# Second mixture of a fused decoder: two-word tickets, multiplied results, addition in memory

## The chip, the cores and the metric

The kernel runs on one core of a Trainium2 chip. The metric is the device time of one execution in microseconds (us); the median of three runs is shown. Engines are named as in the profile: PE is the matrix engine and PEld its weight loads, DVE the vector engine, ACT the scalar engine, POOL the GpSimd engine, and SP the engine that here only issues DMAs.

## The reference, cut to what matters

The program is a decoder of two layers on 128 sequences of 64 tokens, 8192 rows of 128 numbers in all. Only the last step and the attention ahead of it bear on this change: a mixture of 8 experts, each with room for 512 rows, of which each row picks two.

```python
logits = relu(x @ rw1 + rb1) @ rw2 + rb2
vals, ids = top_k(logits, K)                       # K = 2
probs = softmax(vals, axis=-1)                     # two shares per row
pos_tok = ...                                      # place of the pick in its expert's list
keep = pos_tok < CAP                               # CAP = 512
disp = zeros((E, CAP, C)).at[ids_f, pos_c].add(xr * keep[:, None])
h = relu(einsum('enc,ech->enh', disp, ew1) + eb1[:, None, :])
eo = einsum('enh,ehc->enc', h, ew2) + eb2[:, None, :]
y = eo[ids_f, pos_c] * (probs_f * keep)[:, None]
x = layernorm(x + y.reshape(B, T, K, C).sum(axis=2))
```

## The kernel before

The program runs in stages, each a block with its own semaphores, and all engines meet between blocks. Three stages matter, and in each the rows go in 16 groups of 512 (`GC` = 4 tiles of 128 columns, `TG` = 4), in two lanes j = 0 and 1.

**The attention stage** (`cross_attention`, called with `strided=False`) also routes. A round takes the two lanes of one group pair. PE turns x, projects, weights and scores; DVE does softmax, sums and the router's choice (`Router.choose`, `Router.assign`, L1495 and L1552). For each group `assign` gives each pick a place in its expert's list, copies four plus four row numbers into a ticket (L1599) and turns the places into indices (L1600, semaphore `placed`). POOL then sends the tickets (`Router.send`, L1614): one indirect DMA for each pick and tile, 128 of them, each writing one 4-byte number per row into the table `second_in` in memory. PE waits for `placed` before it starts the next output (the row of the bias, L121), since the ranks lie in the same PSUM bank. SP loads x and the context for a later round (L912, L914), clears `returned` (L894, two rows for each row of x, 512 KB per group, 16 DMAs) and writes x to `row_table` (L901, 256 KB per group).

**The experts' stage** (`capped_experts`) takes the 8 experts in four rounds of two. SP fetches the list of row numbers and the weights. DVE turns the numbers into rows of x and rows of `returned` (a second pick goes 8192 rows further down). POOL fetches four tiles of 128 rows for each expert (L2430) and, when ACT has copied the result out of PSUM (L2502), gives the four tiles back to their rows in `returned` (L2438). PE transposes (L2462), does the first product (L2470) and the second (L2478, L2480). POOL's order is fetches 0, 1; then fetches 2, 3 and give-backs 0, 1; fetches 4, 5 and give-backs 2, 3; fetches 6, 7 and give-backs 4, 5; and give-backs 6, 7. An expert's DVE and ACT work waits (`stored`) until the give-back of the expert two before it in the same lane has landed.

**The last norm** (`last_norm`) loads both rows for a group (L2582, 512 KB), copies the group's shares (L2621), adds x and the two multiplied rows in eight DVE instructions (L2631), and normalises: statistics and their combination on DVE (L198 to L214), a power and a product on POOL (L259, L262), scaling on ACT (L244), and a store of 256 KB by ACT's DMA queue (L2608). SP's next load waits for the sums (`used`), and each lane has one row buffer.

Of the kernel before, what the change touches and what calls it, by code (L numbers as in the profile page):

```python
# [22 lines left out]
D = 128  # L23
# [100 lines left out]
def load_constants(core, tickets):  # L124
# [4 lines left out]
    with ExitStack() as st:  # L129
        nobody = core.sb("nobody", [P, max(t.shape[0] for t in tickets) // P], I32, st)  # L130
        rest = [core.sb(f"row_rest{i}", [1, n], F32, st) for i in range(3)]
        term = [core.sb(f"row_term{i}", [1, n], BF16, st) for i in range(3)]
        with nc.Block() as block:
            @block.sync
            def _(sp):
# [5 lines left out]
                for t in tickets:  # L141
                    sp.dma_start(t.rearrange("(p r) d -> p (r d)", p=P), nobody[:, 0:t.shape[0] // P]).then_inc(emptied, 16)
# [654 lines left out]
def cross_attention(core, name, stream, strided, router=None, dispatched=None, row_table=None, returned=None):  # L797
# [25 lines left out]
    with st:  # L823
# [27 lines left out]
        else:  # L851
            router.open(st)
            norm = [Norm(core, n + f"norm{j}", st, 1e-5, scalar=True) for j in range(2)]
            kept, tabled, zeros_ready, cleared = sem("kept"), sem("tabled"), sem("zeros_ready"), sem("cleared")
            zeros = sb("zeros", [P, GC])
# [19 lines left out]
        with nc.Block() as block:  # L875
            @block.sync
            def _(sp):
# [12 lines left out]
                def clear_returned(G):  # L890
                    rows = returned.rearrange("(i p r) d -> i p (r d)", p=P, i=NG)
                    for j in range(2):
                        to = rows[bass.ds(2 * G + j, 1), :, :].rearrange("i p (r c) -> p (i r) c", c=GC)
                        sp.dma_start(to, zeros[:, :].unsqueeze(1).to_broadcast([P, 2, GC])).then_inc(cleared, 16)  # L894

                def table_rows(G):
                    for j in range(2):
                        g = 2 * G + j
                        at = g * GC if isinstance(g, int) else sp.snap(g * GC)
                        sp.wait_ge(kept, g + 1)  # L900
                        sp.dma_start(row_table.rearrange("(p n) d -> p (n d)", p=P)[:, bass.ds(at, GC)],  # L901
                                     stream[:, bass.ds(at, GC)]).then_inc(tabled, 16)

                if not strided:
                    sp.wait_ge(zeros_ready, 1)
                    clear_returned(0)

                def load(G):
# [6 lines left out]
                    if not strided:  # L915
                        clear_returned(G)
# [6 lines left out]
                if not strided:  # L923
                    table_rows(NG // 2 - 2)
                    table_rows(NG // 2 - 1)
                    sp.wait_ge(tabled, 16 * NG)
                    sp.wait_ge(cleared, 16 * NG)
# [272 lines left out]
            def _(dve):  # L1200
# [110 lines left out]
                if not strided:  # L1311
                    dve.tensor_copy(bias_all[:, :], core.col("x_bv").to_broadcast([P, P])).then_inc(bias_spread, 1)
                    dve.memset(zeros[:, :], 0.0).then_inc(zeros_ready, 1)
# [32 lines left out]
class Router:  # L1346
# [17 lines left out]
    def open(self, stack):  # L1364
# [9 lines left out]
        else:  # L1374
            self.rows = [[sb(f"rows{q}{j}", [P, GC]) for j in range(2)] for q in range(2)]
            self.ticket = [[sb(f"ticket{q}{j}", [P, 2 * TG], I32) for j in range(2)] for q in range(2)]
# [175 lines left out]
    def assign(self, dve, G, q, bank):  # L1552
# [34 lines left out]
        for j in range(2):  # L1587
# [10 lines left out]
            else:  # L1598
                dve.tensor_copy(self.ticket[q][j][:, :], self.numbers[:, bass.ds(g, 1), :].rearrange("p g c -> p (g c)"))  # L1599
            dve.tensor_scalar(self.index[q][j][:, :, :], place, float(E * self.region), None, ALU.add).then_inc(self.placed, 1)  # L1600

    def send(self, pool, g, q, j, array, picks=(0, 1)):
# [8 lines left out]
        for k in picks:  # L1611
            for t in range(TG):
                what = self.sent_rows[k][q][j][:, t, :] if self.carry else self.ticket[q][j][:, k * TG + t:k * TG + t + 1]
# [204 lines left out]


def share_plan(core, name, stack):  # L1820

    return {"share": core.sb(name + "share", [P, NG, 2, TG], F32, stack)}
# [542 lines left out]
def capped_experts(core, name, router, plan, second_in, row_table, returned):  # L2365
# [9 lines left out]
    with st:  # L2375
# [8 lines left out]
        e2, total, keep = sb("e2", [P, NG, TG]), sb("total", [P, NG, TG]), sb("keep", [P, NG, 2, TG])  # L2384
        ids, ids_f, second = sb("ids", [P, E, TG], I32), sb("ids_f", [P, E, TG]), sb("second", [P, E, TG])
        rows_f = sb("rows_f", [P, E, TG])
        row_of = [sb(f"row_of{j}", [P, TG], I32) for j in range(2)]
        back_to = [sb(f"back_to{j}", [P, TG], I32) for j in range(2)]
        ids_loaded, ids_ready, listed, fetching = sem("ids_loaded"), sem("ids_ready"), sem("listed"), sem("fetching")
# [6 lines left out]
        e_ready, step = sem("e_ready"), sem("step")  # L2396
# [6 lines left out]
        with nc.Block() as block:  # L2403
            @block.sync
            def _(sp):
# [13 lines left out]
                sp.dma_start(ids[:, :, :], second_in.rearrange("(e p t) d -> p e (t d)", p=P, t=TG)).then_inc(ids_loaded, 16)  # L2419
# [3 lines left out]
            def _(pool):  # L2423
# [10 lines left out]
                def give_back(e, j):  # L2434
                    pool.wait_ge(y_ready, e + 1)
                    pool.sem_inc(fetching, 1)
                    for t in range(TG):
# [3 lines left out]
                                                oob_is_err=False).then_inc(stored[j], 16)  # L2441
# [4 lines left out]
                with pool.Fori(1, E // 2) as G:  # L2446
                    for j in range(2):
                        fetch(2 * G + j, j)
                    for j in range(2):
                        give_back(2 * G + j - 2, j)  # L2450
                for j in range(2):
                    give_back(E - 2 + j, j)
# [33 lines left out]
            def _(act):  # L2486
                def body(G):
# [9 lines left out]
                    for j in range(2):  # L2497
# [10 lines left out]
            def _(dve):  # L2508
                def row_list(e, j):
                    dve.tensor_copy(row_of[j][:, :], rows_f[:, bass.ds(e, 1), :].rearrange("p e t -> p (e t)")).then_inc(listed, 1)  # L2510

                def body(G, last=False):
                    for j in range(2):
# [3 lines left out]
                        dve.tensor_copy(back_to[j][:, :], ids_f[:, bass.ds(e, 1), :].rearrange("p e t -> p (e t)"))  # L2517
# [9 lines left out]
                for j in range(2):  # L2527
# [3 lines left out]
                dve.tensor_copy(ids_f[:, :, :], ids[:, :, :]).then_inc(ids_ready, 1)  # L2531
                dve.wait_ge(ids_ready, 1)
                dve.tensor_scalar(second[:, :, :], ids_f[:, :, :], float(B * S), float(B * S), ALU.is_ge, ALU.mult)\
                   .then_inc(ids_ready, 1)
                dve.wait_ge(ids_ready, 2)
                dve.tensor_tensor(rows_f[:, :, :], ids_f[:, :, :], second[:, :, :], ALU.subtract).then_inc(ids_ready, 1)
# [229 lines left out]
```

## Time and profile before

| what | us |
|---|---|
| median of 3 runs (2369.77 to 2374.33) | 2369.89 |
| the profiled execution | 2369.71 |
| its span, first to last instruction | 2367.5 |
| attention stage with routing, from 1887.4 to 2174.6 | 287.2 |
| experts' stage, from 2174.6 to 2285.9 | 111.3 |
| last norm, from 2285.9 to 2367.5 | 81.6 |

The span is that of the one profiled execution; 2.2 us of its own time lie around it. The stage limits are the first instructions of each block in the timeline. In the timeline a row gives the start, the length, the engine, the line, the operation with the tiles that it writes and reads, and in brackets how long the engine had been idle and which instruction or DMA ended that.

### The profile page before, as it was taken

How to read it: one execution, taken by the hardware profiler on the slowest of the kernel's cores; microseconds unless marked ns; L12 is line 12 of the kernel's file. 1: busy time of each engine (PE TensorE's matmuls, PEld its weight loads, DVE VectorE, ACT ScalarE, POOL GpSimd, SP SyncE). 2: the span in 40 equal slices, each digit the busy share in tenths (PEclk: the TensorE clock that was granted, in tenths of full speed). 3: DMA queues.
4: the chain of work that ended last, by engine and by line, in shares of the span. 5: the costliest groups of instructions: out<-in, count | busy, mean ns of one | idle time of the engine just before them, and what ended most of it. 6: DMA issues, size and time to landing. Idle time of an engine off the chain costs nothing. (4 is left out here: it accounts for less than half of the span.)

```text
span 2367.5 us, 45696 instructions
## 1 busy us (share of the span) xinstructions
PE 1848.2 (78%) x15381; PEld 1368.2 (58%) x15381; DVE 1283.8 (54%) x4209; ACT 1008.0 (43%) x1768; POOL 632.1 (27%) x708
## 2 busy tenths in 40 slices
PE   6999997899999698677732999999576388872930
PEld 3777675577777577455432999999443244430620
DVE  4666665566666697456552333333388554541138
ACT  2555453465555244443420222222387455551213
POOL 0000000000000011166552333333222125665632
PEclk9999998999999798877766999999777689985975
DMA  3111110111110220111103666666311034211235
GB/s 131 42 29 38 31 31 26 51 45 49 44 33 17 70 75 21 41 51 50 39 32 112 193 189 191 190 194 189 102 54 36 25 105 99 87 43 32 69 92 155
DMA packets 157280, 183.54 MB, mean 78 GB/s; under 512 B 59897, under 2 KB 90213, under 8 KB 156922
## 3 DMA queue, kind: packets, MB, share of 16 engines
q1 hardware_dynamic: 140028, 157.87, 22.8%
q0 software_dynamic: 14848, 20.19, 2.7%
q10 hardware_dynamic: 2304, 4.20, 0.5%
q8 instruction: 56, 0.92, 0.2%
q14 instruction: 44, 0.36, 0.1%
HBM read 112.70 MB, written 37.98 MB: 64 GB/s over the span
## 5 line engine op out<-in xcount | busy, mean ns | idle before, releaser
L1983 POOL DMA_INDIRECT first_out<-gated_y,gated_xs x144 | 139.8, 971 | 281.6 <-DVE gated_y L2087 257.5
L2076 DVE TENSOR_TENSOR gated_hT<-psum,gated_gate 128x512 f32<-128x512 f32 x144 | 99.7, 692 | 207.0 <-PE psum L2019 207.0
L1614 POOL DMA_INDIRECT first_in<-first_rows,first_index x128 | 129.1, 1009 | 104.6 <-DVE first_index L1600 64.4
L1614 POOL DMA_INDIRECT second_in<-second_ticket,second_index x128 | 125.3, 979 | 106.1 <-DVE second_index L1600 65.9
L2019 PE MATMUL psum<-gated_xT,gated_wg 128*128 128x256 f32 x576 | 149.0, 381 | 2.0 <-DMA gated_wu<-in_e_wu 2.0
L2019 PE MATMUL psum<-gated_xT,gated_wu 128*128 128x256 f32 x576 | 148.6, 381 | 0.0
L2031 PEld LDWEIGHTS psum<-gated_wd,gated_hT 128*128 128x128 f32 x1152 | 139.9, 192 | 4.9 <-DVE gated_hT L2076 1.3
L2031 PE MATMUL psum<-gated_wd,gated_hT 128*128 128x128 f32 x1152 | 140.3, 275 | 0.9 <-DVE gated_hT L2076 0.9
L2061 ACT ACTIVATE gated_gate<-psum 128x512 f32<-128x512 f32 x144 | 86.0, 597 | 124.4 <-PE psum L2019 124.4
L259 POOL TENSOR_TENSOR rotary_norm_rstd<-rotary_norm_var,half 128x4 f32<-128x4 f32 x16 | 16.2, 1010 | 386.2 <-DVE rotary_norm_var L214 386.2
L2019 PEld LDWEIGHTS psum<-gated_xT,gated_wu 128*128 128x128 f32 x576 | 110.0, 191 | 15.2
L2052 ACT ACTIVATE gated_xT<-psum 128x256 f32<-128x256 f32 x72 | 27.6, 383 | 200.8 <-PE psum L2006 200.8
L2019 PEld LDWEIGHTS psum<-gated_xT,gated_wg 128*128 128x128 f32 x576 | 104.2, 191 | 13.5 <-issue 2.3
L259 POOL TENSOR_TENSOR self_norm_rstd<-self_norm_var,half 128x4 f32<-128x4 f32 x16 | 16.1, 1007 | 355.0 <-DVE self_norm_var L214 355.0
L702 DVE TENSOR_REDUCE self_negmax<-psum 128x16 bf16<-128x1024 f32 x64 | 78.2, 1223 | 46.8 <-PE psum L506 46.7
L702 DVE TENSOR_REDUCE rotary_negmax<-psum 128x16 bf16<-128x1024 f32 x64 | 78.1, 1221 | 33.4 <-PE psum L506 33.4
L624 ACT ACTIVATE rotary_probT<-psum 128x1024 f32<-128x1024 f32 x64 | 65.5, 1023 | 44.9 <-PE psum L524 44.9
L624 ACT ACTIVATE self_probT<-psum 128x1024 f32<-128x1024 f32 x64 | 65.5, 1023 | 36.1 <-PE psum L524 36.1
L501 PE MATMUL psum<-rotary_kbd,rotary_qT 64*128 64x256 f32 x512 | 73.5, 406 | 8.2 <-DMA rotary_qT<-rotary_q_flat 4.8
L501 PE MATMUL psum<-self_kbd,self_qT 64*128 64x256 f32 x512 | 73.5, 406 | 8.0 <-DMA self_qT<-self_q_flat 5.6
L631 ACT ACTIVATE self_prob<-psum 128x1024 f32<-128x1024 f32 x64 | 65.5, 1024 | 32.2 <-PE psum L515 32.2
L631 ACT ACTIVATE rotary_prob<-psum 128x1024 f32<-128x1024 f32 x64 | 65.6, 1025 | 31.7 <-PE psum L515 31.7
(420 smaller groups left out, 4576.6 us busy)
## 6 DMA issues: line engine op xcount, KB each, us to landing
gated_wg<-in_e_wg SPq DMA_DIRECT2D x72, 256.0 KB, 3.1
gated_wu<-in_e_wu SPq DMA_DIRECT2D x72, 256.0 KB, 3.5
gated_wd<-in_e_wd SPq DMA_DIRECT2D x72, 256.0 KB, 2.9
gated_xs<-first_in SPq DMA_DIRECT2D x72, 130.0 KB, 2.4
recurrence_picks_rows<-first_out SPq DMA_DIRECT2D x16, 512.0 KB, 3.8
returned<-context_zeros SPq DMA_DIRECT2D x16, 512.0 KB, 5.8
last_rows<-returned SPq DMA_DIRECT2D x16, 512.0 KB, 4.4
strided_cT<-in_ctx_last SPq DMA_DIRECT2D x16, 320.0 KB, 3.3
```

The costliest lines, as they stand in the source:

```text
L259: pool.tensor_tensor(self.rstd[:, :], self.var[:, :], self.core.half[:, :], ALU.pow).then_inc(self.rstd_ready, 1)
L501: pe.matmul(buf[:, m, c * half:(c + 1) * half], qT[j][rows, c, p, :, :].rearrange("p b s -> p (b s)"), kbd[j][rows, c, p, :, :].rearrange( ...
L624: act.activation(probT[(u - 1) % 2][:, :, :].rearrange("p h q -> p (h q)"), pt_bank.rearrange("p m c -> p (m c)"), ACT.Copy).then_inc(prob ...
L631: act.activation(prob[u % 2][:, :], buffer("score", u).rearrange("p m c -> p (m c)"), ACT.Exp)\
L702: dve.tensor_reduce(negmax[u % 2][:, :], buffer("score", u).rearrange("p m (h k) -> p (m h) k", k=S), AX.X, ALU.max, negate=True).then_inc ...
L1614: pool.indirect_dma_start(array, bass.IndirectOffsetOnAxis(ap=self.index[q][j][:, k, t:t + 1].bitcast(U32), axis=0), what, None, **bounds) ...
L1983: pool.indirect_dma_start(returned, bass.IndirectOffsetOnAxis(ap=xs[u][:, t, D:D + 1].bitcast(U32), axis=0), y[u % 2][:, t, :], None, boun ...
L2019: r = pe.matmul(bank[:, k * BLOCK:(k + 1) * BLOCK], w[:, col:col + P], xT[u % 2][:, :], start=True, stop=True, skip_group_check=True)
L2031: r = pe.matmul(out_bank[t], hT[u % 2][:, k, t * P:(t + 1) * P], wd[i][:, k, :], start=k == 0, stop=k == HB - 1)
L2052: act.activation(xT[u % 2][:, :], x_bank, ACT.Copy).then_inc(x_copied, 1)
L2061: act.activation(gate[m][:, :], gate_bank(m), ACT.Silu).then_inc(gate_ready, 1)
L2076: dve.tensor_tensor(hT[u % 2][:, 2 * m:2 * m + 2, :].rearrange("p k q -> p (k q)"), up_bank(m), gate[m][:, :], ALU.mult).then_inc(h_ready, 1)
```

## The change

The ticket becomes two 32-bit words: the row number, and the difference between the score of this pick and the score of the other one. `second_in` gets two columns. The experts' stage loads both columns as `listing`; a sigmoid of the second is the row's share. ACT multiplies each row of the result by its share on the way out of PSUM, in four instructions of 128 columns. `returned` shrinks to one row for each row of x; the attention stage no longer clears it but writes x into it, beside `row_table`. POOL's give-backs add to it (`compute_op=ALU.add`), and, since two experts may add to the same row, each waits until all four DMAs of the expert before it have landed. The last norm loads one row set straight into `total` and starts with the statistics; its next load waits until ACT has read the buffer.

```diff
 class Router
-    self.ticket = ... sb(f"ticket{q}{j}", [P, 2 * TG], I32) ...
+    self.ticket = ... sb(f"ticket{q}{j}", [P, 2, TG, 2]) ...
-    dve.tensor_copy(self.ticket[q][j][:, :], self.numbers[:, bass.ds(g, 1), :].rearrange("p g c -> p (g c)"))
+    for k in range(2):
+        dve.tensor_copy(self.ticket[q][j][:, k, :, 0].bitcast(I32), numbers)
+        dve.tensor_tensor(self.ticket[q][j][:, k, :, 1], self.high[j][:, k, :], self.high[j][:, 1 - k, :], ALU.subtract)
 cross_attention, sync
-    clear_returned(G)          # 512 KB of zeros per group
+    for rows in (row_table, returned):
+        sp.dma_start(rows...[:, bass.ds(at, GC)], stream[:, bass.ds(at, GC)]).then_inc(tabled, 16)
 capped_experts, gpsimd
-    def give_back(e, j):
-        pool.wait_ge(y_ready, e + 1)
+    def give_back(G, j):
+        if j:
+            pool.wait_ge(stored[0], 16 * TG * (G + 1))
+        elif again(G):
+            pool.wait_ge(stored[1], 16 * TG * G)
+        pool.wait_ge(y_ready, 2 * G + j + 1)
...
-            oob_is_err=False).then_inc(stored[j], 16)
+            oob_is_err=False, compute_op=ALU.add).then_inc(stored[j], 16)
 capped_experts, scalar
-    act.activation(y[j][:, :], bank(j, 1), ACT.Copy).then_inc(y_ready, 1)
+    for t in range(TG):
+        i = act.activation(y[j][:, at], bank(j, 1)[:, at], ACT.Copy, scale=share_of[j][:, t:t + 1])
+    i.then_inc(y_ready, 1)
-    act.activation(e2[:, :, :], router.lead[:, :, :], ACT.Exp).then_inc(e_ready, 1)
+    act.wait_ge(ids_loaded, 16)
+    act.activation(share[:, :, :], listing[:, :, :, 1], ACT.Sigmoid).then_inc(share_ready, 1)
 capped_experts, vector
+    dve.tensor_copy(share_of[j][:, :], share[:, bass.ds(e, 1), :]...).then_inc(shared, 1)
-    (three instructions that split the list into rows, seven that make the shares)
 last_norm, sync and vector
-    sp.wait_ge(used, g - 1)
-    sp.dma_start(rows[j][:, :, :], by_pick[:, :, bass.ds(at, GC)]).then_inc(loaded[j], 16)
+    sp.wait_ge(norm[j].applied, G)
+    sp.dma_start(total[j][:, :], rows[:, bass.ds(at, GC)]).then_inc(loaded[j], 16)
-    (the copy of the shares and eight scalar_tensor_tensor for each group)
     norm[j].on_vector_first(dve, G, total[j])
```

On DVE, at the end of `assign` in the attention stage, one lane reads as follows before; `second_place` is the place, `second_index` what PE and POOL wait for.

```order
L1591 SCALAR_TENSOR_TENSOR second_place<-second_which,second_count 128x8
L1593 REGISTER_ALU
L1599 REGISTER_ALU
L1599 COPY second_ticket<-second_numbers 128x8
L1600 TENSOR_SCALAR second_index<-second_place 128x8
```

The same place now:

```order
L1577 SCALAR_TENSOR_TENSOR second_place<-second_which,second_count 128x8
L1579 REGISTER_ALU
L1587 REGISTER_ALU
L1587 COPY second_ticket<-second_numbers 128x4
L1588 TENSOR_TENSOR second_ticket<-second_high 128x4
L1587 COPY second_ticket<-second_numbers 128x4
L1588 TENSOR_TENSOR second_ticket<-second_high 128x4
L1589 TENSOR_SCALAR second_index<-second_place 128x8
```

Four short instructions stand ahead of the index in place of one.

On POOL, the experts' stage reads as follows before; `capped_xs` are fetches, `returned` give-backs, and the rows between the two L2446 ISA and COMPARE_AND_BRANCH are a loop of three turns.

```order
L2430 DMA capped_xs<-row_table,capped_row_of 128x128 x8
L2446 UNCONDITIONAL_BRANCH
L2446 ISA
L2427 REGISTER_ALU
L2430 DMA capped_xs<-row_table,capped_row_of 128x128 x4
L2425 REGISTER_ALU
L2430 DMA capped_xs<-row_table,capped_row_of 128x128 x4
L2438 DMA returned<-capped_y,capped_back_to 16384x128 x8
L2446 REGISTER_ALU
L2446 COMPARE_AND_BRANCH
```

And now, the loop having two turns:

```order
L2414 DMA capped_xs<-row_table,capped_row_of 128x128 x16
L2426 DMA returned<-capped_y,capped_back_to 8192x128 x8
L2438 UNCONDITIONAL_BRANCH
L2438 ISA
L2411 REGISTER_ALU
L2414 DMA capped_xs<-row_table,capped_row_of 128x128 x4
L2409 REGISTER_ALU
L2414 DMA capped_xs<-row_table,capped_row_of 128x128 x4
L2422 ISA
L2423 ISA
L2426 DMA returned<-capped_y,capped_back_to 8192x128 x4
L2420 REGISTER_ALU
```

The order of fetches and give-backs is the one of before with its first turn written out; what is new are the waits (L2420, L2422) that split the eight give-backs of a turn into four and four.

## Rows read from the trace of the kernel before

**Rows 1.** The stages: length, busy PE, PEld, DVE, ACT, POOL, clock, DMA share, GB/s
```profile
1887.40:2174.60 287.20, 203.35 (x1493) 110.97 (x1493) 123.47 (x673) 135.04 (x257) 144.81 (x160) 0.83 0.27 76
2174.60:2285.90 111.30, 82.26 (x416) 57.04 (x416) 15.91 (x43) 20.45 (x33) 63.35 (x64) 0.87 0.23 67
2285.90:2367.50 81.60, 0.00 (x0) 0.00 (x0) 64.27 (x304) 26.34 (x64) 20.56 (x32) 0.50 0.53 154
```
**Rows 2.** Waits in the attention stage: us in total, times, longest
```profile
PE psum L121 <- DVE second_index L1600: 17.8, 7, 2.8
```
**Rows 3.** Timeline of the attention stage, end of one round's routing
```profile
2117.92 0.17 DVE L1599 COPY second_ticket<-second_numbers 128x8 int32<-128x8 int32 x1
2118.00 0.17 DVE L1600 TENSOR_SCALAR second_index<-second_place 128x8 int32<-128x8 f32 x1
...
2118.31 0.58 PE L121 MATMUL psum<-rows,ones_b 128*128 128x256 bf16 x2 [2.79 <-DVE second_index L1600]
```
**Rows 4.** Timeline, start of the experts' stage, the row list on DVE
```profile
2176.86 0.18 DVE L2531 CAST capped_ids_f<-capped_ids 128x32 f32<-128x32 int32 x1 [1.00 <-DMA capped_ids<-second_in]
...
2177.51 0.24 DVE L2510 CAST capped_row_of<-capped_rows_f 128x4 int32<-128x4 f32 x2
```
**Rows 5.** Timeline of the experts' stage, POOL's DMAs and DVE waiting for their landing
```profile
2198.21 0.99 POOL L2430 DMA_INDIRECT capped_xs<-row_table,capped_row_of  x1 [9.44 <-DVE capped_row_of L2510]
...
2208.60 1.03 POOL L2438 DMA_INDIRECT returned<-capped_y,capped_back_to  x1 [0.30 <-issue]
...
2212.51 0.97 POOL L2438 DMA_INDIRECT returned<-capped_y,capped_back_to  x1 [0.30 <-ACT capped_y L2502]
...
2216.01 0.17 DVE L2517 CAST capped_back_to<-capped_ids_f 128x4 int32 x1 [15.32 <-DMA returned<-capped_y,capped_back_to]
...
2217.61 0.97 POOL L2438 DMA_INDIRECT returned<-capped_y,capped_back_to  x1 [0.30 <-issue]
...
2221.75 0.18 DVE L2517 CAST capped_back_to<-capped_ids_f 128x4 int32 x1 [3.67 <-DMA returned<-capped_y,capped_back_to]
...
2223.20 0.16 DVE L2510 CAST capped_row_of<-capped_rows_f 128x4 int32 x1
...
2259.30 0.98 POOL L2438 DMA_INDIRECT returned<-capped_y,capped_back_to  x1 [0.30 <-issue]
...
2261.57 0.17 DVE L2517 CAST capped_back_to<-capped_ids_f 128x4 int32<-128x4 f32 x1 [3.00 <-DMA returned<-capped_y,capped_back_to]
```
**Rows 6.** Timeline of the experts' stage, its last round
```profile
2253.61 7.13 PE L2470 MATMUL psum<-capped_xT,capped_w 128*128 128x512 f32 x16 [0.33 <-ACT capped_xT L2490]
...
2266.66 0.60 ACT L2502 ACTIVATE capped_y<-psum 128x512 f32<-128x512 f32 x1 [6.92 <-PE psum L2480]
...
2272.59 0.60 ACT L2502 ACTIVATE capped_y<-psum 128x512 f32<-128x512 f32 x1 [5.33 <-PE psum L2480]
...
2274.06 0.97 POOL L2438 DMA_INDIRECT returned<-capped_y,capped_back_to  x1 [1.12 <-ACT capped_y L2502]
```
**Rows 7.** Timeline of the last norm, two rounds' first sums, and the last group
```profile
2298.74 1.14 DVE L2631 SCALAR_TENSOR_TENSOR last_total<-last_rows,last_factor,X 128x128 f32<-128x128 f32 x4 [0.26 <-DVE last_factor L2621]
...
2307.87 1.14 DVE L2631 SCALAR_TENSOR_TENSOR last_total<-last_rows,last_factor,X 128x128 f32<-128x128 f32 x4 [0.26 <-DVE last_factor L2621]
...
2360.08 0.87 DVE L198 BATCH_NORM_STATS2 last_norm_stats<-last_total 128x6 f32<-128x128 f32 x4
...
2363.23 1.65 ACT L244 ACTIVATE last_y<-last_total,last_norm_offset,last_norm_rstd 128x128 f32<-128x128 f32 x4 [2.62 <-POOL last_norm_offset L262]
```
**Rows 8.** DMA issues: out<-in, queue, count, KB each, median us from issue to landing
```profile
last_rows<-returned SPq DMA_DIRECT2D x16, 512.0 KB, 4.4
...
rotary_xs<-in_x SPq DMA_DIRECT2D x16, 256.0 KB, 2.9
...
capped_xs<-row_table,capped_row_of POOLq DMA_INDIRECT x32, 2.6
...
ffn_w<-in_f_w SPq DMA_DIRECT2D x2, 256.0 KB, 2.6
```

More of the change, by code:

```diff
@@ L889, in _ @@
                     router.on_sync(sp)
[L890 to L894, printed above, removed]
                 def table_rows(G):
@@ L1375, in open @@
             self.rows = [[sb(f"rows{q}{j}", [P, GC]) for j in range(2)] for q in range(2)]
-            self.ticket = [[sb(f"ticket{q}{j}", [P, 2 * TG], I32) for j in range(2)] for q in range(2)]
+            self.ticket = [[sb(f"ticket{q}{j}", [P, 2, TG, 2]) for j in range(2)] for q in range(2)]
         self.rT = [sb(f"rT{j}", [P, GC]) for j in range(2)]
@@ L2383, in capped_experts @@
         y = [sb(f"y{j}", [P, GC]) for j in range(2)]
-        e2, total, keep = sb("e2", [P, NG, TG]), sb("total", [P, NG, TG]), sb("keep", [P, NG, 2, TG])
-        ids, ids_f, second = sb("ids", [P, E, TG], I32), sb("ids_f", [P, E, TG]), sb("second", [P, E, TG])
-        rows_f = sb("rows_f", [P, E, TG])
+        listing, share = sb("listing", [P, E, TG, 2]), sb("share", [P, E, TG])
+        share_of = [sb(f"share_of{j}", [P, TG]) for j in range(2)]
         row_of = [sb(f"row_of{j}", [P, TG], I32) for j in range(2)]
         back_to = [sb(f"back_to{j}", [P, TG], I32) for j in range(2)]
-        ids_loaded, ids_ready, listed, fetching = sem("ids_loaded"), sem("ids_ready"), sem("listed"), sem("fetching")
+        ids_loaded, share_ready, listed, fetching = sem("ids_loaded"), sem("share_ready"), sem("listed"), sem("fetching")
+        shared = sem("shared")
         blank = sem("blank")
@@ L2445, in _ @@
                     fetch(j, j)
-                with pool.Fori(1, E // 2) as G:
+                for j in range(2):
+                    fetch(2 + j, j)
+                for j in range(2):
+                    give_back(0, j)
+                with pool.Fori(2, E // 2) as G:
                     for j in range(2):
@@ L2554, in _, with last_norm @@
                 body(E // 2 - 1, last=True)
-def last_norm(core, name, plan, returned, out):
+def last_norm(core, name, returned, out):
     nc = core.nc
@@ L2563, in last_norm @@
     with st:
-        rows = [sb(f"rows{j}", [P, 2, GC]) for j in range(2)]
-        factor = [sb(f"factor{j}", [P, 2, TG]) for j in range(2)]
         total = [sb(f"total{j}", [P, GC]) for j in range(2)]
@@ L2570, in last_norm @@
         stored = [sem(f"stored{j}") for j in range(2)]
-        first, half, used = sem("first"), sem("half"), sem("used")
-        by_pick = returned.rearrange("(k p n) d -> p k (n d)", k=2, p=P)
+        rows = returned.rearrange("(p n) d -> p (n d)", p=P)
         with nc.Block() as block:
@@ L2617, in body @@
                     for j in range(2):
-                        g = 2 * G + j
-                        if again(G):
-                            dve.wait_ge(norm[j].applied, G)
-                        dve.tensor_copy(factor[j][:, :, :], plan["share"][:, bass.ds(g, 1), :, :].rearrange("p g k t -> p (g k) t"))\
-                           .then_inc(first, 1)
-                        dve.wait_ge(first, g + 1)
-                        dve.wait_ge(loaded[j], 16 * (G + 1))
-                        for k in range(2):
-                            if k:
-                                dve.wait_ge(half, g + 1)
-                            for t in range(TG):
-                                at = slice(t * D, (t + 1) * D)
-                                other = total[j][:, at] if k else core.X[:, bass.ds(g * GC + t * D, D)]
-                                i = dve.scalar_tensor_tensor(total[j][:, at], rows[j][:, k, at], factor[j][:, k, t:t + 1],
-                                                             other, ALU.mult, ALU.add)
-                            i.then_inc(used if k else half, 1)
-                        dve.wait_ge(used, g + 1)
+                        dve.wait_ge(loaded[j], 16 * (G + 1))
                         norm[j].on_vector_first(dve, G, total[j])
```

71 lines of the change are left out of this document (25 added, 46 removed).

## The prediction

> **What bounds the kernel now.** The change touches the last 480 us. I first split these with the table of busy time by stage [rows 1]. The attention stage is 287 us with no engine full, so it is a chain of waits; the experts' stage is 111 us with PE busy for 82 and POOL for 63; the last norm is 82 us with DVE busy for 64. An average hides what ends each, so I then read the waits and the timeline.
>
> In the attention stage PE waits for the ticket's index in 7 of 8 rounds, 17.8 us in all [rows 2]; DVE's instructions ahead of that index are therefore on the path. In the experts' stage the products of a round take PE 2272.59 - 2253.61 = 19.0 us [rows 6], and with the turning some 20.3; PE fills the round, and POOL does too: eight fetches take 2208.60 - 2198.21 = 10.4 us, and four give-backs 3 x 1.27 + 0.97 = 4.8 us, so 10.4 + 2 x 5.1 = 20.6 us [rows 5]. Anything POOL must wait for there lengthens the round. In the last norm a round of two groups takes 2307.87 - 2298.74 = 9.13 us, nearly all of it DVE [rows 7].
>
> **Attention stage: about +1.9 us.** Four short DVE instructions replace one ahead of the index, three more. Such instructions start 0.08 us apart (2117.92 and 2118.00 [rows 3]), so the first lane's index comes 0.24 us later. PE starts 0.14 us after it [rows 3], so this goes through, 7 times on PE and once at the end, where POOL's last 16 sends wait for it: 8 x 0.24 = 1.9 us. The second lane's later index falls into DVE's idle time while PE works. At least nothing comes of it, at most (0.17 us each, not overlapped) 4.1 us. A ticket of 8 bytes needs the same 128 DMAs on POOL; I give that nothing. The zeros (16 DMAs of 512 KB) go and 16 DMAs of 256 KB come on SP, at a time when SP waits for PE and ACT anyway: nothing either, and if their absence relieves the loads of x it is a small gain.
>
> **Experts' stage: about +9.6 us.** (a) The row list loses three dependent DVE steps: 2177.51 - 2176.86 = 0.65 us earlier [rows 4], and POOL with it. The sigmoid and a table load on ACT lie beside the first fetches, 5 us for four. (b) ACT's copy grows from one instruction of 0.60 us [rows 6] to four of 128 columns, 1.65 us as in the last norm [rows 7], +1.05 us for each expert. (c) The new wait: a give-back starts only when the one before it has landed. Behind it on POOL stand the next fetches, and behind these PE.
>
> The landing L, from the end of POOL's fourth instruction to the engine that waits for it, was 2.5, 3.2 and 1.3 us for plain writes [rows 5]; these are three of six such waits, and I take 2.2. An adding write is not in this trace. It cannot land sooner than a plain one, as it writes as well; from above I add a whole read, the gather's landing after POOL's instruction, 2.6 - 1.0 = 1.6 us [rows 8], which gives 3.8. The two share their start and their signal, so I take half of it, **L = 3.0**, and keep 2.2 and 3.8 for the range. From a result's end to POOL's start takes 0.9 us (2273.19 to 2274.06 [rows 6]); I use that after each landing.
>
> Now the schedule. The first give-back starts 0.65 us earlier, at 2207.95 [rows 5]. A turn of POOL is 4.8 + L + 0.9 + 4.8 + 0.3 + 10.4 = 21.2 + L. One thing more: the second fetch waits for a row list that DVE writes after its own wait for the landing. From the landing to the list's end DVE needs 2223.36 - 2221.75 = 1.6 us [rows 5], and one more short copy now; with POOL's 0.9 that is 2.65 us, against 5.5 us of POOL's own work from the last give-back on. It decides from L = 2.85 up and adds L - 2.85. At L = 3.0 a turn is 24.35 us, two of them 48.7. Then the last round: either PE decides (fetch lands 1.3 us after the give-back starts, 0.65 us turning and copying, 13.05 us of products [rows 6], 1.65 us ACT, 0.9 us: 17.5 us) or POOL (2 x (4.8 + L + 0.9) = 17.4 us): 17.5. Then 4.8 + L + 0.9 = 8.7 to the last give-back, 4.8 for it, and L = 3.0. Sum: 2290.65. Before, POOL ended at 2274.06 + 4.8 = 2278.85 [rows 6], with a landing of 2.2 at 2281.05. So +9.6 us; the same sum is +6.1 at L = 2.2 and +15.9 at L = 3.8. ACT's extra microsecond is inside the 17.5 and otherwise covered by POOL; without the landing waits it would cost 4 x 1.05 us by itself, through PE and the end.
>
> **Last norm: about -12.1 us.** The eight products (1.14 us for four [rows 7]) and the copy of the shares with its waits (0.4) leave DVE; a group then costs it 4.57 - 2 x 1.14 - 0.4 = 1.85 us, 3.7 for a round. DVE is no longer the bound. With one buffer for each lane, what bounds next is a lane's own circle: load, statistics, POOL, ACT, next load. From statistics to ACT's end is 2363.23 + 1.65 - 2360.08 = 4.80 us [rows 7]; SP's start and DVE's wake are some 0.25; the load lies between. Loads of 256 KB from memory landed in 2.6 and 2.9 us in earlier stages, and 512 KB here, beside the stores, in 4.4 [rows 8]. I take 3.1, nearest to the load of the same size and count (2.9), with a little for the stores. Circle: 8.15 us against 9.13. The stage: 3.2 (first load) + 1.85 (second lane) + 4.8 + 7 x 8.15 + 2.6 (last store, 2364.9 to 2367.5) = 69.5 us against 81.6. The ends are 2.6 (-16.1) and 4.4 (-1.7).
>
> Here the row and a rule part. The row for 512 KB says 4.4 us. The Trainium skill (DMA: Bandwidth & Descriptors, Anatomy of one DMA) fits 2.0 us plus bytes at 436 GB/s, for DMAs that GpSimd issues. An estimate by that page is 3.2 us for 512 KB, which this trace does not bear out, and 2.6 us for 256 KB; by it the stage would gain 16.1 us and the total come out 4 us lower.
>
> **Sum.** 1.9 + 9.6 - 12.1 = -0.6 us on the profiled execution's own 2369.71: **2369.1 us**, level with the median of the runs, 2369.89. About 0.2% (4.7 us) is what a measurement of this kernel can tell from no change; so the forecast is no change, because a gain at the end is paid for in the experts' stage. Its own range is 2365 to 2374.
>
> **The rivals.**
> - **A, faster.** The adding write lands like a plain one (+6.1) and the shorter load in 2.6 us (-16.1): -8.1, 2361.6 us. For it: a landing of 1.3 us exists [rows 5], and a load of 2.6 [rows 8]. Against: stores run beside every load.
> - **B, slower: the old sum is read in series.** To add, the DMA engines read the result and the old row, then write. If the two readings go through the same queue one after the other, the landing doubles, L = 4.4 in place of 2.2, eight times on POOL's path. By the schedule above that is +20.7, in all +10.5: 2380.2 us. It decides from about L = 3.7, where the total passes +4.7. For it: every give-back waits now. Against: 64 KB in each DMA is little for 16 engines. The Trainium skill (Collectives: The Full Stack, The bandwidth ceiling) says that an add in a DMA costs two source reads on one ring and so half the rate; no row here shows it.
> - **C, slower: POOL itself takes longer** to issue an adding DMA, say 1.3 us for 0.97. A give-back then takes 6.1 us, a turn 2.6 more; the parts grow by 5.2 + 2.5 + 1.3 + 1.3: 2379.4 us. Against: gathers and scatters alike take 0.97 to 1.03 [rows 5].
> - **D, the last norm does not do what the edit says**: its loads still land in 4.4 us, because the stores and not the bytes set that. Circle 9.45, -1.7: 2379.5 us.
>
> **How the numbers follow.** Forecast 0.38, A 0.27, B 0.21, C 0.09, D 0.05. So faster 0.27, same 0.38, slower 0.35. The range reaches to A and B, a little beyond: 2360 to 2383; some 8 in 100 lie below and 12 above, where C and B meet, or where PE's clock falls in its new gaps (0.87 in the stage now [rows 1]).
>
> **What would show it.** In the experts' stage: 23 to 26 us between the starts of the first give-backs of two turns, POOL idle before every second group of four with a DMA as its releaser, and PE waiting for fetched rows. L is read there directly. In the last norm: DVE idle with the load as releaser, a round near 8.2 us, loads near 3.1. In the attention stage: the index 0.24 us later, no other change. The prediction is wrong if L is above 3.7 or below 2.2, if the adding DMAs are longer on POOL, if the norm's round is not between 7.6 and 9.1 us, or if the attention stage moves by more than 4 us.

## The result, and the profile after

The change makes the kernel slower: median 2391.14 us (2388.73 to 2393.58, four runs) for 2370.44 us beside it, ratio 1.0084 with a 95% interval of 1.0066 to 1.0101. No change was forecast, 2369.1 us, with a range from 2360 to 2383; the time lies outside it.

The profiled execution took 2393.01 us with a span of 2391.2. Busy time by stage, as in [rows 1]: the attention stage, the experts' stage and the last norm.

```profile
1891.80:2182.64 290.84, 205.94 (x1493) 112.17 (x1493) 126.20 (x720) 134.78 (x257) 144.70 (x160) 0.82 0.20 60
2182.64:2319.41 136.77, 97.17 (x416) 67.33 (x416) 14.99 (x42) 25.98 (x58) 81.88 (x64) 0.75 0.29 55
2319.41:2391.20 71.79, 0.00 (x0) 0.00 (x0) 25.40 (x160) 26.34 (x64) 19.31 (x32) 0.50 0.40 117
```

| stage | before | after | moved | forecast |
|---|---|---|---|---|
| attention | 287.2 | 290.8 | +3.6 | +1.9 |
| experts | 111.2 | 136.8 | +25.5 | +9.6 |
| last norm | 81.6 | 71.8 | -9.8 | -12.1 |

The sum is +19.3. The two spans differ by 23.7, because the attention stage began 4.4 us later here, ahead of anything that the change touches. Other profiles below, with the same code up to there, begin it between 1887.4 and 1893.2, so these 4.4 us are the spread of executions.

So the experts' stage is where the time went: POOL's busy time there rose from 63.4 to 81.9 us for the same 64 DMAs. One turn of POOL in the timeline, from the give-back of an even expert to that of the next:

```profile
2243.35 1.62 POOL L2426 DMA_INDIRECT returned<-capped_y,capped_back_to  x1 [0.30 <-issue]
...
2249.00 1.54 POOL L2426 DMA_INDIRECT returned<-capped_y,capped_back_to  x1 [0.30 <-issue]
2252.66 0.17 DVE L2516 COPY capped_back_to<-capped_listing 128x4 int32 x1 [16.43 <-DMA returned<-capped_y,capped_back_to]
2253.45 1.54 POOL L2426 DMA_INDIRECT returned<-capped_y,capped_back_to  x1 [2.90 <-DMA returned<-capped_y,capped_back_to]
...
2260.83 1.08 POOL L2414 DMA_INDIRECT capped_xs<-row_table,capped_row_of  x1 [0.30 <-issue]
...
2271.37 1.62 POOL L2426 DMA_INDIRECT returned<-capped_y,capped_back_to  x1 [0.30 <-issue]
```

Read the second column first: an adding give-back holds POOL for 1.54 to 1.62 us, where a plain one held it 0.97 to 1.03 [rows 5]. Then the brackets: the second four begin 2.90 us after the end of the first four, released by the DMA's landing. The turn is 7.2 + 2.9 + 7.1 + 0.3 + 10.2 + 0.3 = 28.0 us. The forecast had 4.8 + 3.9 + 4.8 + 0.3 + 10.4 = 24.2, and 0.15 more for the row list, so the wait came out a microsecond shorter and the eight issues 4.7 us longer.

The last round, which answers to [rows 6]:

```profile
2281.30 1.54 POOL L2426 DMA_INDIRECT returned<-capped_y,capped_back_to  x1 [2.75 <-DMA returned<-capped_y,capped_back_to]
...
2290.10 0.17 DVE L2516 COPY capped_back_to<-capped_listing 128x4 int32<-128x4 int32 x1 [8.15 <-DMA returned<-capped_y,capped_back_to]
...
2290.95 1.54 POOL L2426 DMA_INDIRECT returned<-capped_y,capped_back_to  x1 [2.57 <-DMA returned<-capped_y,capped_back_to]
2291.80 2.04 PE L2470 MATMUL psum<-capped_w,capped_h 128*128 128x128 f32 x8 [3.66 <-DVE capped_h L2521]
...
2302.78 1.14 ACT L2497 ACTIVATE capped_y<-psum,capped_share_of 128x128 f32<-128x128 f32 x4 [13.32 <-PE psum L2472]
2304.77 1.54 POOL L2426 DMA_INDIRECT returned<-capped_y,capped_back_to  x1 [6.74 <-ACT capped_y L2497]
```

DVE waits 8.15 us for a landing before it may overwrite the list of rows to give back to, and its half of the hidden layer stands behind that wait; PE's last second product waits for that half. It then runs eight matmuls in 2.04 us, where the same eight took 1.13 to 1.16 us ten microseconds earlier: the granted clock is 0.50 from 2291.8 to 2302.8, its lower level (1.2 GHz), and was 1.00 (2.4 GHz) from 2282.1 to 2288.1, before PE stood. POOL waits for its result, 6.74 us.

In the last norm, the first lane's statistics in two rounds that follow each other:

```profile
2330.23 0.87 DVE L198 BATCH_NORM_STATS2 last_norm_stats<-last_total 128x6 f32<-128x128 f32 x4 [4.75 <-DMA last_total<-returned]
...
2338.71 0.87 DVE L198 BATCH_NORM_STATS2 last_norm_stats<-last_total 128x6 f32<-128x128 f32 x4 [4.78 <-DMA last_total<-returned]
```

And its DMA issues (KB each, median us from issue to landing):

```profile
last_total<-returned SPq DMA_DIRECT2D x16, 256.0 KB, 3.4
out<-last_y ACTq DMA_DIRECT2D x16, 256.0 KB, 3.7
```

DVE now stands 4.8 us before each first lane, released by the load; a round is 8.48 us for 9.13 [rows 7].

### The profile page after: what moved, and what is told of

Read it like the earlier page. It is cut to its first block and busy times, and to the rows that moved or that the text cites. A ratio compares the mean times of both kernels' runs of the same rounds, so it can differ in the third digit from the quotient of the medians.

```text
span 2391.2 us, 45522 instructions
## 1 busy us (share of the span) xinstructions
PE 1872.5 (78%) x15381; PEld 1382.1 (58%) x15381; DVE 1246.2 (52%) x4111; ACT 1013.5 (42%) x1793; POOL 649.1 (27%) x708
## 5 line engine op out<-in xcount | busy, mean ns | idle before, releaser
L1695 PE MATMUL psum<-ffn_xT,ffn_w 128*128 128x512 f32 x128 | 73.9, 742 | 9.2 <-DVE ffn_res L1774 8.9
L631 ACT ACTIVATE self_prob<-psum 128x1024 f32<-128x1024 f32 x64 | 65.5, 1024 | 32.6 <-PE psum L515 32.6
```

What stands on the lines that cost most here:

```text
L631: act.activation(prob[u % 2][:, :], buffer("score", u).rearrange("p m c -> p (m c)"), ACT.Exp)\
L1695: pe.matmul(bank(j, BLOCKS[k]), w1[:, k * P:(k + 1) * P], xT[j][:, :], start=True, stop=True)\
```

## The experiments

Twelve kernels were run, each beside the kernel before, whose median was 2369.9 to 2371.8 us there; where an interval is given, it is that of the ratio to it. Stage lengths come from one profile each. In the diffs "-" is the changed kernel, unless the text says otherwise.

| kernel | attention | experts | last norm | median |
|---|---|---|---|---|
| before | 287.2 | 111.2 | 81.6 | 2370.4 |
| after | 290.8 | 136.8 | 71.8 | 2391.1 |
| plain_write | 290.8 | 119.3 | 72.0 | 2371.8 |
| unchained | 290.8 | 125.9 | 72.0 | 2380.0 |
| relu_first | 290.8 | 132.9 | 72.0 | 2387.1 |
| two_sets | 290.8 | 112.7 | 64.4 | 2356.5 |
| interleaved | 290.8 | 151.8 | 72.0 | 2404.3 |
| norm_four | 290.8 | 136.7 | 44.6 | 2362.9 |
| index_first | 290.4 | 136.9 | 72.1 | 2389.0 |
| four_copies | 294.8 | 110.8 | 82.3 | 2379.2 |
| before_four | 287.2 | 111.2 | 79.8 | 2369.0 |
| two_sets_four | 288.2 | 112.6 | 61.4 | 2352.2 |

**plain_write**

```diff
-  oob_is_err=False, compute_op=ALU.add).then_inc(stored[j], 16)
+  oob_is_err=False).then_inc(stored[j], 16)
```

> The changed kernel with its give-backs as plain writes instead of additions; every wait stays. The output is not the reference's: the last share written to a row replaces x and the other share. Theory 1 (POOL's issue of an adding DMA, 1.54 us for 0.97, is most of the loss): each DMA back to 0.97, a turn of POOL from 27.2 and 28.0 to about 23, the experts' stage from 136.8 to about 120, the total to about 2374. Theory 2 (the waits for landings, and what stands behind them, are most of it): the stage stays above 130, the total above 2384. A landing that is the same 1.75 us after POOL's instruction as with the addition says that adding costs nothing in the memory.

Ratio 0.9997 (0.9982 to 1.0011). The stage falls by 17.4 us. The give-backs by line, first here, then in the changed kernel (their duration in ns is min, median, max):

```profile
L2426 POOL DMA_INDIRECT returned<-capped_y,capped_back_to x32: 969/971/1027, 2211.8 to 2289.7; - x32
...
  DMA returned<-capped_y,capped_back_to: 9.9, 4
...
DMA to landing us min/median/max: 2.1/2.2/3.4
```
```profile
L2426 POOL DMA_INDIRECT returned<-capped_y,capped_back_to x32: 1538/1542/1623, 2216.1 to 2310.3; - x32
...
  DMA returned<-capped_y,capped_back_to: 10.3, 4
...
DMA to landing us min/median/max: 2.7/3.3/4.6
```

The addition alone is 0.57 us more on POOL for each DMA and 1.1 us more from issue to landing, so 0.5 us after the issue. The four waits for a landing are almost as long without it, 9.9 us for 10.3 (the first is longer there, 3.4 for 2.1, the other three shorter, 2.2 for 2.6 to 2.9). Theory 1 holds, but the last sentence of the expectation falls: the addition does cost something in the memory.

**unchained**

```diff
-  returned = nc.dram_tensor("returned", (B * S, D), ...)
+  returned = nc.dram_tensor("returned", (2 * B * S, D), ...)
-  if j:
-      pool.wait_ge(stored[0], 16 * TG * (G + 1))
-  elif again(G):
-      pool.wait_ge(stored[1], 16 * TG * G)
-  dve.tensor_copy(row_of[j][:, :], rows).then_inc(listed, 1)
+  dve.tensor_scalar(row_of[j][:, :], rows, B * S - 1, None, ALU.bitwise_and).then_inc(listed, 1)
```

> The changed kernel with the adding DMAs kept, but each pick has a row set of its own, so that no give-back has to wait for the landing of the one before it; the attention stage writes x to both sets, and the last norm loads the first set alone (the second picks are left out of the output). Theory 1 (issue): POOL is then full, a turn is 10.4 + 8 x 1.85 = 25.2 us, the stage about 127, the total about 2381 or a little more for the third write of x. Theory 2 (waits): the stage falls to 118 or less, the total to 2373 or less.

Ratio 1.0030 (1.0016 to 1.0044); the stage is 125.9, the turn 25.4 us (2211.80 to 2237.25 and 2262.69). This is near theory 1's numbers, 127 and 25.2. With two_sets below as the base (112.7, neither adding nor waiting), the additions alone cost 13.2 us, with POOL full, and the waits alone, in plain_write, 6.6. With the additions in place the waits cost more: 136.8 - 125.9 = 10.9.

**relu_first**

```diff
-  dve.wait_ge(stored[j], 16 * TG * G)
-  (copies into back_to and share_of)
   (wait for the weights, DVE's half of the hidden layer, the next row list)
+  dve.wait_ge(stored[j], 16 * TG * G)
+  (copies into back_to and share_of)
```

> The changed kernel, with DVE's half of the hidden layer and the next row list ahead of its wait for a landing, instead of behind it. If PE's late second product in the last round (3.66 us behind DVE, then at half clock) comes from that order, PE's wait goes, the last give-back starts when the landing of the one before it allows, 2298.0 + 2.6 = 2300.6 for 2304.8, and the stage gains 4 us; with row lists earlier perhaps 1 to 2 more. If the clock alone matters, or POOL's issue alone, no more than 1 us.

Ratio 1.0061 (1.0040 to 1.0082). The stage falls by 3.9 us, as expected of the order. The last give-back is now released by the landing ahead of it, not by ACT:

```profile
2287.32 1.54 POOL L2426 DMA_INDIRECT returned<-capped_y,capped_back_to  x1 [2.67 <-DMA returned<-capped_y,capped_back_to]
...
2297.12 1.54 POOL L2426 DMA_INDIRECT returned<-capped_y,capped_back_to  x1 [2.72 <-DMA returned<-capped_y,capped_back_to]
```

What is left, 132.9 - 112.7 = 20.2 us, is near the sum of the two single costs, 13.2 + 6.6 = 19.8; those two kernels were not run in this order, so the agreement is not a proof. PE was busy for 87.0 us in this stage and for 97.2 in the changed kernel, with the same 416 matmuls: in the last round the second product of the last expert runs without a wait and its eight matmuls take 1.16 us again, so its half clock belongs to the order of waits.

**two_sets**

```diff
-  (adding give-backs that wait for each other; x written to returned)
+  (plain writes to two row sets that are cleared, with no wait between them)
   last_norm, vector
+  dve.tensor_tensor(total[j][:, :], rows[j][:, 0, :], core.X[:, bass.ds(g * GC, GC)], ALU.add).then_inc(half, 1)
+  dve.wait_ge(half, g + 1)
+  dve.tensor_tensor(total[j][:, :], total[j][:, :], rows[j][:, 1, :], ALU.add).then_inc(used, 1)
```

> The changed kernel's tickets and multiplied results, but plain writes to two row sets that are cleared as in the kernel before, no waits between give-backs, and a last norm that adds x and both rows in two instructions of 512 columns. The experts' stage: 112 to 114 us, that of before plus ACT's 0.54 us an expert where it is not covered; if the multiplying on ACT is itself a large cost, over 116. The last norm: DVE has 1.85 + 2 x 0.65 = 3.15 us for a group, a lane's circle 1.3 + 4.8 + 0.3 = 6.4 us, so 8 x 6.4 + 9 = 60 us for 81.6, unless loads of 512 KB beside the stores cannot keep up, then 66 to 75. The total 2351, with slow loads up to 2364.

Ratio 0.9936 (0.9916 to 0.9956): faster than both kernels. The experts' stage is 1.5 us above that of before. This is the price of multiplying on ACT less what the earlier row list gives back: the first fetch starts 3.35 us into the stage for 3.96. The last norm is 64.4 and not 60, since its round is 6.95 us (DVE's first sums at 2316.05 and 2323.00) and not 6.4. Two instructions of 512 columns take 2 x 0.69 us where eight of 128 took 2.28.

**interleaved**

```diff
   for j in range(2):
       fetch(2 * G + j, j)
-  for j in range(2):
       give_back(G - 1, j)
```

> The changed kernel, computing the same, with POOL's order within a turn altered: fetch, give-back, fetch, give-back in place of two fetches and two give-backs. The landing that a give-back waits for then has four fetches, 5.2 us, to pass in. If the landing waits and POOL's longer issue add up, the waits (2.1 to 2.9 us, eight in all, six of them in turns) shrink to nothing in the turns, POOL is full at 25.2 us a turn, and the stage falls from 136.8 to about 128 (125.9 was the stage without any wait); the total to about 2382. The rival: a fetch that comes later keeps PE waiting as much as the wait did, and the stage stays above 133.

Ratio 1.0141 (1.0121 to 1.0161), the slowest in the table: the rival is right. The first give-back of a turn waits 4.6 us for ACT's result, and now the second fetch stands behind it; PE, which takes experts in pairs, waits for that fetch:

```profile
2226.62 1.12 PE L2452 MATMUL psum<-ident,capped_xs 128*128 128x128 f32 x4 [9.16 <-DMA capped_xs<-row_table,capped_row_of]
```

Here a wait on a queue is priced by what stands behind it, not by its length: hiding 2.9 us behind a fetch cost 15.

**norm_four** (four lanes, each with its buffers, in place of two in the last norm)

```diff
-  total = [sb(f"total{j}", [P, GC]) for j in range(2)]
+  total = [sb(f"total{j}", [P, GC]) for j in range(4)]
```

> The changed kernel with four lanes in the last norm in place of two, each with its own row buffer, so that a lane's circle (load, statistics, POOL, ACT, next load, 8.4 us) serves four groups and not two. If the circle with its load of 3.4 us bounds the stage, it falls from 71.8 to 16 x (1.9 to 2.5) + 9 = 40 to 49 us, the total to about 2366. If the loads and stores themselves are the bound (0.40 of the DMA engines are busy now), they get longer and the stage stays above 60.

Ratio 0.9969 (0.9960 to 0.9979). The stage falls to 44.6 us with loads of 3.6, so the circle with its load was the bound, as the forecast took it to be.

**before_four** (the same four lanes in the kernel before)

> The kernel before with four lanes in the last norm. DVE has 64.3 us of work there and was taken as the bound, so a lane more should give only what DVE idled: the stage goes from 81.6 to 72 to 74 us. If the lane's circle had been the bound it falls below 65. It also says what of the gain of the four lanes is due to the loads of one row set: the changed kernel fell by 27 us with them.

Ratio 0.9991 (0.9982 to 1.0001). The stage falls by 1.9 us alone: there DVE is the bound, and more so than its 64.0 us of busy time say. From its first sum at 2291.90 to its last instruction's end at 2361.86 it is busy for 63.9 of 70.0 us; the other 6.1 are small gaps between its instructions, 2.2 of them twelve waits for its own copy of the shares. The expected 72 to 74 left those gaps out and was wrong.

**index_first**

```diff
+  dve.tensor_scalar(self.index[q][j][:, :, :], place, float(E * self.region), None, ALU.add).then_inc(self.placed, 1)
   (the four ticket instructions)
-  dve.tensor_scalar(self.index[q][j][:, :, :], place, float(E * self.region), None, ALU.add).then_inc(self.placed, 1)
+  (then_inc(self.ticketed, 1) on the last of them; POOL waits for that)
```

> The changed kernel with the index ahead of the four ticket instructions on DVE, and a semaphore of its own for the tickets, which POOL alone waits for. If the attention stage's 3.6 us (287.2 before, 290.8 in five profiles) come from PE's wait for the index, they go, and a little more, as the one ticket copy of the kernel before goes from PE's path too: the stage is 286 to 287, the total 4 lower than the changed kernel, 2387. If they come from the sends of 8-byte tickets or from the writes of x, the stage stays at 290.8.

Ratio 1.0081 (1.0064 to 1.0098), and the stage at 290.4: the expectation falls. PE's waits in this stage, of the changed kernel and of this one:

```profile
PE psum L121 <- DVE second_index L1589: 18.9, 7, 2.8
```
```profile
PE psum L121 <- DVE second_index L1585: 16.6, 7, 2.4
```

The wait did shrink by 2.3 us, and PE's busy time for the same 1493 matmuls rose from 205.9 to 206.9, so most came back elsewhere on the path; the section on the prediction says where.

**four_copies** (against the kernel before)

```diff
-  dve.tensor_copy(self.ticket[q][j][:, :], ...)
+  for k in range(4):
+      part = self.numbers[:, bass.ds(g, 1), 2 * k:2 * k + 2]...
+      dve.tensor_copy(self.ticket[q][j][:, 2 * k:2 * k + 2], part)
```

> The kernel before, its one copy of eight row numbers into the ticket cut into four copies of two: three more short DVE instructions ahead of the index, and nothing else of the change. If the attention stage's 3.6 us come from those instructions (1.1 of it in PE's wait for the index, the rest in PE at a lower granted clock), the stage is 290 to 291 here too, with PE busy for 205 to 206 us in place of 203.4 and a clock of 0.89 in place of 0.94 in the middle rounds. If they come from tickets of 8 bytes or from the subtraction, it stays at 287 to 288.

Ratio 1.0037 (1.0023 to 1.0051). Three more short DVE instructions are enough, and without any other part of the change they cost 7.6 us here and not 3.6; one round takes 34.3 us beside neighbours of 30.7: PE waits in it once more, 2.50 us for DVE (`context_kT`, at 2013.12), and the granted clock falls a second time there. Why DVE came late in that round was not found. The stage in the kernel before is [rows 1]; here:

```profile
1887.37:2182.20 294.83, 207.99 (x1493) 113.80 (x1493) 128.42 (x721) 134.92 (x257) 145.10 (x160) 0.82 0.25 74
```

**two_sets_four** (two_sets with four lanes, and one copy of the row numbers in place of two)

> The kernel of two_sets with four lanes in the last norm and one copy of the row numbers in place of two in the ticket; it computes the same as the kernels before and changed. DVE has 47.5 us of work in that last norm and nothing else waits long, so the stage goes from 64.4 to 47.5 + 8 to 9 at its ends = 56 us, and the total from 2356.5 to about 2348. If the loads of 512 KB and the stores bind (0.62 of the DMA engines were busy), the stage stays above 61.

Ratio 0.9923 (0.9906 to 0.9939): 18 us under the kernel before and the fastest. The last norm is 61.4, not 56, for the reason that before_four shows. The attention stage is 288.2: one ticket instruction fewer gave back 2.6 us.

**add_gather** and **add_half**

```diff
   fetch (add_gather)
-  bounds_check=row_table.shape[0] - 1, oob_is_err=False)
+  bounds_check=row_table.shape[0] - 1, oob_is_err=False, compute_op=ALU.add)
   give_back (add_half)
-  ap=back_to[j][:, t:t + 1], y[j][:, t * D:(t + 1) * D]
+  ap=back_to[j][0:64, t:t + 1], y[j][0:64, t * D:(t + 1) * D]
```

> The changed kernel with the fetches adding into their tile as well (a fetched row is then added to what the tile held, so the output is not the reference's). If POOL's longer time belongs to the addition in any indirect DMA, a fetch takes 1.5 us for 1.0 and the queue's packets grow as they did for the give-backs; if it belongs to writing to memory with an addition, a fetch stays at 1.0.

> The changed kernel with 64 rows in each give-back in place of 128 (half of the rows are left out of the output). If POOL's time in an adding DMA goes with what it writes for each row (two packets for a row in place of one), 64 adding rows take what 128 plain ones take, about 1.0 us. If the longer time is a fixed cost of the addition, they take 1.2 us or more.

One run each, 2405.1 and 2383.4 us. The fetches of add_gather, and the give-backs of add_half:

```profile
L2414 POOL DMA_INDIRECT capped_xs<-row_table,capped_row_of x32: 1530/1559/1642, 2182.3 to 2282.7; - x32
```
```profile
L2426 POOL DMA_INDIRECT returned<-capped_y,capped_back_to x32: 1397/1406/1480, 2212.2 to 2301.4; - x32
```

The extra time belongs to the addition, in a gather too, and hardly to the rows: half of them save 0.13 us. POOL's queue over the experts' stage, in plain_write, the changed kernel, add_gather and add_half:

```profile
q0 software_dynamic: 2048, 3.18, 9.2%
```
```profile
q0 software_dynamic: 5632, 3.19, 17.7%
```
```profile
q0 software_dynamic: 9216, 3.19, 21.2%
```
```profile
q0 software_dynamic: 3584, 2.40, 13.0%
```

Of 64 plain DMAs each makes 2048 / 64 = 32 packets. An adding one makes (5632 - 1024) / 32 = 144, and with 64 rows (3584 - 1024) / 32 = 80: one for each row and 16 more. So the packets halve nearly with the rows and POOL's time does not; the guess of "two packets for a row" was wrong.

## Why the prediction was wrong

**The step that failed is the price of an adding DMA on POOL.** The schedule of the experts' stage took four give-backs as 4.8 us, POOL issuing as before, on the ground that gathers and scatters alike take 0.97 to 1.03 us [rows 5]. Neither of them adds. It was 1.54 to 1.62. The prediction had named longer adding DMAs on POOL as a sign that it is wrong. That the ground was thin is seen in rival C, which names the mechanism but had 1.3 us and a chance of 0.09. Its own arithmetic, 10.3 us for 0.33 more, gives 17.8 us for 0.57: 2386.9 us, 4.2 under the median. That this comes so close is partly chance, as it keeps waits that are a microsecond too long and lacks a late product of PE. Piece by piece, in the stage as it ran: two turns of POOL took 55.2 us for 48.7 (2216.13 to 2271.37), the next stretch 19.6 for 17.5 (to 2290.95), the one to the last give-back 13.8 for 8.7 (to 2304.77), and that give-back's four DMAs 7.1 for 4.8. Together they are 16 us too short, the whole miss of this stage. The range ended at 2383 because C's price had been chosen and not bounded: the landing was bounded from both sides, and the issue, which stands eight times in every turn, was not.

**The landing waits: right in kind, too long in size.** From POOL's fourth issue to the next start was 2.1 to 2.9 us, where L + 0.9 = 3.9 was used; DVE, which waits for the same landing, starts 1.3 to 2.1 us after the end of that issue in its six waits (as 2278.55 to 2280.40, 2288.38 to 2290.10, 2250.54 to 2252.66), below the range for L of 2.2 to 3.8. Plain ones were there after 1.3 to 1.4 in five of six waits of plain_write (as 2263.17 to 2264.46), and after 2.6 in one. With plain writes and all waits the stage is +8.1 us against the +9.6 of the sum, but that is partly luck: two turns took 46.4 us for 48.7 and the stretch to the last give-back 7.0 for 8.7, while the stretch before that one took 20.6 for 17.5. Rival B, in which the two reads follow each other and the landing doubles, is refuted: it needs L = 4.4, and from issue to landing it is 3.3 us for 2.2, with half of that difference POOL's own issue. The Trainium skill (Collectives: The Full Stack, The bandwidth ceiling) says that an add halves the rate in large collectives. The trace does not show that here: these DMAs of 64 KB landed 1.1 us later and not twice as late.

**Who stands behind DVE's wait was seen in one place and missed in another.** The prediction followed the wait for the landing to the next row list. The same wait stands ahead of DVE's half of the hidden layer, and so of PE's second product, in the last round: 3.66 us of PE's waiting and a product at half clock, 3.9 us of the stage by relu_first. That is most of the 5.1 us by which the stretch to the last give-back outran its 8.7. The clock was named as a risk only.

**ACT's copy** was priced at +1.05 us; from PSUM it grew from 0.60 to 1.14, +0.54, and two_sets shows it at 1.5 us for the stage, with the row list's 0.6 us gain taken off.

**The attention stage: the right place, half the size.** PE's wait for the index grew by 1.1 us, 17.8 to 18.9 [rows 2], and not by 1.7. But PE's busy time for the same matmuls grew by 2.6 [rows 1]. What the sum left out there is PE's clock. The granted clock is in the third column from the right; two stretches of the stage in the kernel before, and after:

```profile
1987.40:2017.40 30.00, 24.53 (x188) 13.37 (x187) 14.96 (x82) 16.99 (x34) 17.67 (x21) 0.94 0.30 98
2017.40:2047.40 30.00, 24.92 (x189) 13.52 (x188) 14.95 (x82) 17.24 (x34) 18.90 (x22) 0.94 0.27 88
```
```profile
1991.80:2021.80 30.00, 24.72 (x186) 13.62 (x185) 15.42 (x88) 16.11 (x32) 18.02 (x20) 0.89 0.22 70
2021.80:2051.80 30.00, 24.72 (x186) 13.52 (x185) 15.48 (x88) 16.04 (x32) 17.58 (x20) 0.89 0.23 70
```

In these two stretches 0.94 became 0.89; in the 30 us before them and in the 60 behind them it is 0.89, 0.89 and 0.94 in both kernels. Read in steps of 0.1 us, the clock falls to its lower level (1.2 GHz) once in each of the first six rounds, within 1.3 us of the end of PE's wait for the index, and stays there for 3.4 us or for 6.8. In the kernel before it is 6.8 three times, after the change five times. From PE's start behind one index to the next, a round with the long fall takes 30.1 to 30.7 us and one with the short fall 29.2 to 29.6. So two more long falls are about 2 us of the 3.6, an estimate from these rows; the wait for the index itself adds 1.1.

The other runs go the same way: two_sets has five long falls and 290.8 us, two_sets_four four and 288.2, four_copies six, a further short one and 294.8. In index_first three rounds have the long fall; two more have a second short one, behind a wait of PE for ACT of 1.40 us, and take 31.1 and 31.2 us. So the clock is low for 37 us in these six rounds, as in the changed kernel, and that is where most of the 2.3 us went.

That more short DVE instructions are enough for the growth is shown by four_copies, which has nothing else of the change. SP's writes of x are not needed for it, by two_sets, which clears as before, and tickets of 8 bytes cost no more than the 1.0 us that two_sets_four is above the kernel before; POOL's busy time in the stage is the same, 144.8 and 144.7 us [rows 1]. Why a wait that is 0.2 us longer is followed by the long fall in more rounds stays open.

**The last norm** went as told in kind: DVE off the path, the lane's circle the bound, and not rival D, which needs loads of 4.4 us. The load took 3.4 us for the assumed 3.1, the round 8.48 for 8.15, the stage 71.8 for 69.5. The Trainium skill (DMA: Bandwidth & Descriptors, Anatomy of one DMA) leads, by a fit for DMAs that GpSimd issues, to an estimate of 2.6 us for 256 KB; SP's loads here, beside the stores, took 3.4.

## What to carry to other kernels

An operation that the trace has not shown gets a price bounded from both sides on every resource that it uses, the issuing engine first: one that stands on a full queue 32 times is dear at half a microsecond. Before a copy or a product is moved into a DMA, ask what it orders: the additions to the same memory wait for each other here, and each wait is paid by what stands behind it, on that queue and on the engines that wait for the same landing. And when a load replaces work on an engine, the buffers have to grow with it: the gain of the last norm was 9.8 us with two lanes and 37 with four.

## What the runs showed of the hardware

- An indirect DMA that adds holds POOL for 1.54 us in place of 0.97 (128 rows of 512 bytes), whether it gathers or scatters, and 1.41 us with 64 rows. It goes out as one packet for each row and 16 more, 144 for 32, and lands 0.5 us later after its issue. The Trainium skill (Perfetto Trace Analysis, DMA Instruction — SWDGE) says that the profile's end of such an instruction is when the descriptors are written, not when the data has moved; the rows agree, with landings 1.3 to 2.1 us behind that end.
- The Trainium skill (DMA: Bandwidth & Descriptors, Rules for kernel authors) asks for a wait on the earlier DMA's semaphore between additions to the same bytes. Seven such waits cost 6.6 us here with plain writes (plain_write against two_sets) and 10.9 with additions (the changed kernel against unchained); no run here left the wait out where rows coincide.
- The last second product ran at half the clock after PE had waited 3.66 us for DVE: 10.9 us for the 6.0 of the one before it.
